# Low part of the queries on ScalarE and GpSimd, and a new order of work on four engines, in a Mamba, cross-attention and experts layer

## Chip, core and metric

The kernel runs on one core of a Trainium2 chip. The core has five engines that run at the same time, each through its own list of instructions in order, and that meet only through semaphores: TensorE (PE, matmuls; PEld is its weight load), VectorE (DVE), ScalarE (ACT), GpSimd (POOL) and SyncE (SP, which starts DMAs). The metric is the time of one execution on the device, in microseconds.

## What is computed

One decoder layer over 16 sequences of 256 tokens with 128 features, each step followed by a residual and a layer norm. All of it is fp32.

```python
def reference(x, ctx, ...):
    x = _layernorm(x + mamba(x))         # conv of 4 taps, silu, dt, B and C by rmsnorm; then for 256 channels x 16 states
                                         # h = dA_t*h + dBu_t over time; y = sum_n h_n*C_n; gate; projection
    x = _layernorm(x + xattn(x, ctx))    # 8 heads of 128; queries from x, 1024 keys from ctx (96 features), shared by all sequences
    x = _layernorm(x + ffn(x))           # 8 experts of width 128, relu squared, the best 2 weighted by sigmoid of the router
    return x
```

## The kernel before

Every sequence passes four stages, and the stages of neighbouring sequences overlap: `run_pipeline` runs `iteration(i)` for i from -3 to 17, with i = 3 to 12 in a hardware loop (`Fori`) and the others written out. In iteration i the scans belong to sequence i + 1 (front part: i + 2 and i + 3), the attention to sequence i, the experts to i - 1. An iteration has eight slots, h = 0 to 7, one per head. What an engine does in a slot, and in which order, is written out by hand in its `iteration`; the engines do nothing out of that order.

The attention folds Wq and Wk into one matrix per head, so that a head's query is 96 x 256 and is multiplied with the context itself. In slot g (a running number of heads) the kernel works on several heads at once: `queries` and the row maximum for head g + 3 (`LEAD`), `rows` for head g + 2, `scores` and `weigh` for heads g and g - 1, `weigh_values` for head g - 2. The steps that matter here:

- `queries` (L485 to L487) puts the query into PSUM bank `gaps`. ACT copies it to `q_hi` (fp32r, L765). DVE subtracts `q_hi` from the PSUM bank and writes the rest, `q_lo` (L1049). Scores are then three fp32r matmuls: hi x hi, lo x hi, hi x lo (L410 to L412).
- For the row maximum, keys are paired. `row_gaps` (L433) writes half differences over the same bank `gaps`, once for each half of the queries (qt = 0, 1); before the first of these, PE waits for `q_lo`, since DVE must have read the bank. ACT takes the absolute value (`half_gap`, L705), `row_sums` (L443) writes the sums, and DVE takes the maximum of their sum (`row_max`, L971). `rows` (L493) turns the maximum into a row, which ACT copies into `q_hi` as a 97th row (L762).
- `scores` writes one of two PSUM banks `st`; ACT's exp (L666) empties it; `weigh` (L420) multiplies the exps with the context. Two heads share a `weigh` bank `gb`; ACT copies it to `g_t` (L768) every second slot. `weigh_values` (L513) and two DVE instructions (L1101, L1108) finish a head.
- The scans: POOL makes the products `db` (L847, `drive`) and ACT the decays `da` (L675, `decay`), in a ring of four; DVE scans (L949), multiplies by C (L957) and adds up (L963), 16 states per sequence, spread over the slots by `SCANS`; `DECAYS` is the same list, one state ahead.
- Once per sequence: y (L1042, slot 6) and its projection (L569), the first layer norm, the transposition (L550, slot 7), then the queries of the next sequence.

POOL cannot get ahead of ACT or DVE where it waits for them: for `sg` (slot 2), `gs` (slot 7), `step_w` and `step_s` (slot 5), x1 and x2 (slot 4).

Of the kernel before, what the change touches and what calls it, by code (L numbers as in the profile page):

```python
# [91 lines left out]
def decoder(nc, d, out):  # L92
    with ExitStack() as ctx:
# [95 lines left out]
        q_lo = sb("q_lo", [CD + 1, HEADS, L], F32R)  # L189
        mx = sb("mx", [128, QT, CD + 2], F32R)  # L190
# [100 lines left out]
        q_hi_ready = sem("q_hi_ready")  # L291
        q_lo_ready = sem("q_lo_ready")
# [84 lines left out]
        def _(pe):  # L377
# [46 lines left out]
            def row_gaps(g, h, qt):  # L424
# [4 lines left out]
                if qt == 0:  # L429
                    pe.wait_ge(q_lo_ready, g + 1)  # L430
                else:
                    pe.wait_ge(spread_ready, QT * g + 1)
# [89 lines left out]
            def iteration(i):  # L522
                jn, jf, js, jx = i + 3, i + 2, i + 1, i - 1
                for h in range(HEADS):
# [5 lines left out]
                    if valid(jf) and h == 3:  # L530
                        pe.wait_ge(xd_sq_ready, jf + 1)
                        pe.wait_ge(mb_drained, front_base(jf) + 3)
                        values_read(g - 2)
                        mm(mb[0:G3, 0:L], group_mean[:, :], xd_sq[:, :], start=True, stop=True).then_inc(mb_full, 1)
                    if valid_head(g + LEAD) and h < HEADS - 1:
                        queries(i, g, h, nh)
                    if valid_head(g):
                        scores(g, hd, 0)
                    if valid(jf) and h == 0:
# [4 lines left out]
                        m.then_inc(mb_full, 1)  # L544
                    if valid(js) and h == 7:
# [5 lines left out]
                        m.then_inc(mb_full, 1)  # L551
                    if valid_head(g):
                        scores(g, hd, 1)
                    if valid_head(g + 2):
                        rows(g + 2)
                    if valid_head(g - 1):
                        weigh(g - 1, (hd - 1) % HEADS, 2, pairs)
                        weigh(g - 1, (hd - 1) % HEADS, 3, pairs)
                    if valid_head(g + LEAD) and h == HEADS - 1:
                        queries(i, g, h, nh)  # L560
                    if experts and (p == 0 or not last(je)):
                        expert_hidden(je, p)
                    if valid(js) and h == 6:
# [7 lines left out]
                        m.then_inc(mb_full, 1)  # L571
                    if valid_head(g + LEAD) and h == HEADS - 1:
                        row_gaps(g + LEAD, nh, 0)
                        row_sums(g + LEAD, nh, 0)
                    if valid_head(g + LEAD) and h < HEADS - 1:
                        row_gaps(g + LEAD, nh, 0)
                        row_sums(g + LEAD, nh, 0)
# [7 lines left out]
                    if valid_head(g):  # L585
                        scores(g, hd, 2)
                    if valid_head(g - 2):
                        weigh_values(i, g, h, hd, pairs)
                    if valid_head(g + LEAD) and h < HEADS - 1:
                        row_gaps(g + LEAD, nh, 1)  # L590
                        row_sums(g + LEAD, nh, 1)
                    if valid_head(g):
                        weigh(g, hd, 0, pairs)
# [9 lines left out]
                    if valid_head(g + LEAD) and h == HEADS - 1:  # L603
                        row_gaps(g + LEAD, nh, 1)
                        row_sums(g + LEAD, nh, 1)
                    if valid_head(g):
                        scores(g, hd, 3)
                    if valid(jx) and h == 4:
                        pe.wait_ge(fb_drained, 6 * jx + 1)
                        for qt in range(QT):  # L610
                            m = mm(fb[:, E * qt:E * qt + E], x2_t[:, 128 * qt:128 * qt + 128], router_w[:, :], start=True, stop=True)  # L611
                        m.then_inc(fb_full, 1)
# [7 lines left out]
                    if experts:  # L620
# [3 lines left out]
                    if valid_head(g):  # L624
                        weigh(g, hd, 1, pairs)
# [585 lines left out]
```

## Time and profile before

| what | us |
|---|---|
| median of 3 runs (1555.21 to 1556.72) | 1555.38 |
| profiled execution | 1555.65 |
| its span, first to last instruction | 1553.8 |
| PE busy | 1350.5 |
| DVE busy | 1291.0 |
| ACT busy | 1004.4 |
| POOL busy | 497.5 |

Busy time is the time in which an engine had at least one instruction running. A matmul's end is modelled, so PE's busy time also holds short stretches in which it only waits for weights. The granted clock is the share of TensorE's full speed (2.4 GHz) that it was given.

### The profile page before, as it was taken

The page shows a single profiled execution, that of the slowest core. Times are in us where ns is not written, and L with a number is a line of the kernel's source. Part 1 is how long each engine was busy: PE and PEld are TensorE (multiplying, and loading weights), DVE is VectorE, ACT ScalarE, POOL GpSimd, SP SyncE. Part 2 cuts the span into 40 slices and gives each one's busy share as a digit, 9 for nine tenths or more (in the row PEclk, how much of TensorE's full clock was granted, in tenths as well). Part 3 has the DMA queues.
Part 4 walks back from the last instruction along what each step waited for, and adds up shares of the span by engine and source line. Part 5 has one row for each costly group of instructions (what it writes and reads, how often), then busy time and mean ns, then how long its engine had stood idle before and what let it go on. Part 6 is the DMA issues. An engine that isn't in the chain of part 4 may idle for free. (4 is left out here: it accounts for less than half of the span.)

```text
span 1553.8 us, 23126 instructions
## 1 busy us (share of the span) xinstructions
PE 1350.5 (87%) x5696; PEld 891.7 (57%) x5696; DVE 1291.0 (83%) x3118; ACT 1004.4 (65%) x2202; POOL 497.5 (32%) x389
## 2 busy tenths in 40 slices
PE   4128999999989989898998989899898999999996
PEld 2014556666565656566565656656565665656664
DVE  4988898989978988897998888899888999987333
ACT  4436767677757767675766767577676767665552
POOL 2653423333232422324242232424232242420000
PEclk9557999999999999999999999999999999999997
DMA  7032111030202103020210202121030212100000
GB/s 236 5 115 76 42 64 49 4 117 4 100 21 82 38 4 113 4 86 34 82 38 17 100 4 82 38 82 34 5 115 4 82 34 83 35 4 1 4 1 7
DMA packets 33920, 79.45 MB, mean 51 GB/s; under 512 B 4864, under 2 KB 16448, under 8 KB 33824
## 3 DMA queue, kind: packets, MB, share of 16 engines
q1 hardware_dynamic: 33376, 78.29, 14.9%
q14 instruction: 75, 0.61, 0.1%
q8 instruction: 21, 0.34, 0.1%
q10 hardware_dynamic: 448, 0.20, 0.1%
HBM read 75.86 MB, written 2.62 MB: 51 GB/s over the span
## 5 line engine op out<-in xcount | busy, mean ns | idle before, releaser
L420 PE MATMUL gb<-p_t,ctx 128*97 128x512 f32 x1024 | 516.4, 606 | 0.0
L847 POOL TENSOR_TENSOR db<-dtu,b_all 128x512 f32<-128x512 f32 x256 | 344.2, 1361 | 177.6 <-DVE state L949 174.8
L949 DVE TENSOR_TENSOR_SCAN state<-da,db 128x512 f32<-128x512 f32 x256 | 349.3, 1364 | 37.2 <-issue 18.5
L666 ACT ACTIVATE p_t<-st 128x512 f32<-128x512 f32 x512 | 300.8, 590 | 88.4 <-PE st L412 88.1
L705 ACT ACTIVATE w<-gaps 128x512 f32<-128x512 f32 x256 | 152.5, 596 | 232.4 <-PE gaps L433 228.3
L410 PE MATMUL st<-q_hi,key_hi 97*128 97x512 f32 x512 | 267.6, 523 | 1.6 <-ACT p_t L666 0.6
L675 ACT ACTIVATE da<-dt,a_neg 128x256 f32<-128x256 f32 (+1 forms) x512 | 229.0, 500 | 5.6 <-DVE state L949 4.4
L433 PE MATMUL gaps<-key_gap,q_hi 96*128 96x512 f32 x256 | 134.3, 525 | 84.9 <-DVE q_lo L1049 83.0
L411 PE MATMUL st<-q_lo,key_hi 97*128 97x512 f32 x512 | 206.9, 404 | 0.0
L420 PEld LDWEIGHTS gb<-p_t,ctx 128*97 128x97 f32 x1024 | 155.3, 168 | 88.2 <-issue 71.3
L412 PE MATMUL st<-q_hi,key_lo 97*128 97x512 f32 x512 | 205.7, 402 | 0.0
L971 DVE CUSTOM_DVE_ANT_0 larger<-sums,w 128x512 f32<-128x512 f32 x256 | 175.8, 687 | 30.1 <-issue 15.6
L957 DVE TENSOR_TENSOR state<-state,c_all 128x512 f32<-128x512 f32 x256 | 177.0, 691 | 12.7
L963 DVE TENSOR_TENSOR ysum<-ysum,state 128x512 f32<-128x512 f32 x256 | 174.9, 683 | 4.6
L433 PEld LDWEIGHTS gaps<-key_gap,q_hi 96*128 96x128 f32 x256 | 51.9, 203 | 147.3 <-issue 105.5
L410 PEld LDWEIGHTS st<-q_hi,key_hi 97*128 97x128 f32 x512 | 99.5, 194 | 51.2 <-issue 34.9
L411 PEld LDWEIGHTS st<-q_lo,key_hi 97*128 97x128 f32 x512 | 100.7, 197 | 42.2 <-issue 30.8
L443 PE MATMUL sums<-key_sum,q_hi 96*128 96x512 f32 x256 | 116.7, 456 | 6.5 <-DVE mx L971 5.9
L412 PEld LDWEIGHTS st<-q_hi,key_lo 97*128 97x128 f32 x512 | 99.0, 193 | 23.8
L894 POOL TENSOR_TENSOR u<-vz,sg 128x512 f32<-128x512 f32 x16 | 20.4, 1276 | 274.7 <-ACT sg L754 274.7
L1049 DVE TENSOR_TENSOR q_lo<-gaps,q_hi 96x256 fp32r<-96x256 f32 x128 | 52.9, 413 | 51.8 <-ACT q_hi L765 50.7
L513 PEld LDWEIGHTS mb<-wvo,g_t 97*128 97x128 f32 x512 | 82.8, 204 | 15.1 <-ACT g_t L768 1.5
(146 smaller groups left out, 2043.7 us busy)
## 6 DMA issues: line engine op xcount, KB each, us to landing
b_all<-bc_rows SPq DMA_DIRECT2D x64, 512.0 KB, 4.3
c_all<-bc_rows SPq DMA_DIRECT2D x64, 512.0 KB, 6.1
x_t<-in_x_t SPq DMA_DIRECT2D x16, 128.0 KB, 2.1
x_tok<-in_x SPq DMA_DIRECT2D x16, 128.0 KB, 2.1
out<-out_tok SPq DMA_DIRECT2D x16, 128.0 KB, 4.4
w<-in_w SPq DMA_DIRECT2D x2, 512.0 KB, 6.8
p_t<-in_wq_t SPq DMA_DIRECT2D x1, 512.0 KB, 6.0
p_t<-in_wo SPq DMA_DIRECT2D x1, 512.0 KB, 7.3
```

Of the source, the lines that this page charges most:

```text
L410: mm(st[c % 2][:, :], key_hi[:, ks], hi, start=True, stop=False)
L411: mm(st[c % 2][:, :], key_hi[:, ks], lo, start=False, stop=False)
L412: mm(st[c % 2][:, :], key_lo[:, ks], hi, start=False, stop=True).then_inc(st_full, 1)
L420: m = mm(gb[0:CD + 1, :], ctx_1[:, kt, :], p_t[:, kt, :, :].rearrange("p a q -> p (a q)"), start=kt == 0, stop=kt == KT - 1)
L433: mm(gaps[:, :], q_hi[0:CD, h, 128 * qt:128 * qt + 128], key_gap[:, :], start=True, stop=True).then_inc(gaps_full, 1)
L666: fn(p_t[:, CH * (h % 2) + c, :, :], st[c % 2][:, :].rearrange("p (a q) -> p a q", a=2), ACT.Exp).then_inc(p_ready, 1)
L675: m = fn(da[:, n % RING, ct, t], dt[:, ct, t], ACT.Exp, scale=a_neg[:, ct, n:n + 1])
L847: tt(db[:, n % RING], dtu[:, :, :], b_all[:, n:n + 1, :].to_broadcast([128, CT, L]), ALU.mult).then_inc(db_ready, 1)
L949: v.tensor_tensor_scan(state[:, :], da[:, n % RING].rearrange("p c t -> p (c t)"), db[:, n % RING].rearrange("p c t -> p (c t)"), 0.0, ALU ...
L957: v.tensor_tensor(states, states, c_all[:, n:n + 1, :].to_broadcast([128, CT, L]), ALU.mult).then_inc(hc_ready, 1)
L963: v.tensor_tensor(ysum[:, :, :], ysum[:, :, :], state[:, :].rearrange("p (c t) -> p c t", c=CT), ALU.add).then_inc(ysum_done, 1)
L971: v.tensor_tensor_reduce(larger[:, KEYS // 2 * qt:KEYS // 2 * (qt + 1)], sums[:, :], spread[:, qt, :], 0.5, LOWEST, ALU.add, ALU.max, mx[: ...
```

## The change

The low part of a query is no longer computed by DVE. ACT copies the query out of PSUM twice, as `q_hi` (fp32r) and as `q_all` (fp32, two buffers in turn), and POOL subtracts the one from the other. PE's first `row_gaps` waits for `q_all` in place of `q_lo`; `scores` still waits for `q_lo`. ACT's second copy waits until the subtraction of the head two before it is done, since it writes the same buffer.

```diff
+        q_all = sb("q_all", [CD, 2, L])
...
                 if qt == 0:
-                    pe.wait_ge(q_lo_ready, g + 1)
+                    pe.wait_ge(q_all_ready, g + 1)
...
                     if valid_head(g + LEAD):
                         act.wait_ge(q_full, g + LEAD + 1)
                         fn(q_hi[0:CD, nh, :], gaps[0:CD, 0:L], ACT.Copy).then_inc(q_hi_ready, 1)
+                        if due(past := g + LEAD - 1):
+                            act.wait_ge(q_lo_ready, past)
+                        fn(q_all[:, nh % 2, :], gaps[0:CD, 0:L], ACT.Copy).then_inc(q_all_ready, 1)
...
+                    if valid_head(g + LEAD):
+                        pool.wait_ge(q_all_ready, g + LEAD + 1)
+                        tt(q_lo[0:CD, nh, :], q_all[:, nh % 2, :], q_hi[0:CD, nh, :].bitcast(F32), ALU.subtract).then_inc(q_lo_ready, 1)
...
-                    if valid_head(g + LEAD):
-                        dve.wait_ge(q_hi_ready, g + LEAD + 1)
-                        v.tensor_tensor(q_lo[0:CD, nh, :], gaps[0:CD, 0:L], q_hi[0:CD, nh, :].bitcast(F32), ALU.subtract) \
-                            .then_inc(q_lo_ready, 1)
```

All other lines of the diff change only the order within a slot. Steps that were one block (the two `weigh` of the head before, `row_gaps` with `row_sums`, POOL's products of a slot) are placed one by one. The orders, with what occurs only in some slots in brackets:

```
PE before  queries (not 7); scores 0; [gate projection, 0] [transpose x1, 7]; scores 1; rows; weigh 2, weigh 3 (head before);
           [queries, 7]; [expert hidden]; [y projection, 6]; row_gaps 0, row_sums 0; [transpose x2, 4]; scores 2;
           weigh_values; row_gaps 1, row_sums 1 (not 7); weigh 0; [u projection, 2]; [gaps 1, sums 1, 7]; scores 3;
           [router, 4]; [dt projection, 3]; [expert outs]; weigh 1; [conv input, 7]
PE after   weigh 2 (head before); scores 0; [gate projection, 0]; [group mean, 3, first before]; queries (not 7); rows;
           [transpose x1, 7]; weigh 3 (head before); scores 1; [queries, 7]; [expert hidden]; row_gaps 0, row_sums 0 (not 7);
           [y projection, 6]; weigh_values (odd slots); [gaps 0, sums 0, 7]; scores 2; row_gaps 1; weigh_values (even slots);
           weigh 0; row_sums 1; [transpose x2, 4]; [u projection, 2]; [expert outs]; weigh 1; scores 3;
           [dt projection, 3]; [router, 4]; [conv input, 7]

ACT before decay; [gs: abs, exp, ln, 6]; [rms, 3]; exp 0; [step_in, 4]; [x1_hi, 7]; [gs exp, 7]; [sg exp, 2]; [gate copy, 0];
           row copy; q_hi; g_t (every second slot); half_gap 0 (not 7); [std, 1]; [x2 copies, 4]; exp 1; [relu];
           [sg: abs, exp, ln, 1]; half_gap 1 (0 in 7); [std, 6]; [square]; decay; exp 2; decay; [xd, 2]; [half_gap 1, 7];
           [step: abs, exp, ln, 4]; [hs, 7]; [std, 3]; [router exp, 4]; exp 3
ACT after  decay; [step_in, 4]; [rms, 3]; exp 0; [x1_hi, 7]; row copy; q_hi; q_all; [gate copy, 0]; [gs: abs, exp, ln, 6];
           g_t (every second slot); half_gap 0 (not 7); exp 1; [sg exp, 2]; [relu]; [sg: abs, exp, ln, 1];
           half_gap 1 (0 in 7); [square]; exp 2; [x2 copies, 4]; decay; [half_gap 1, 7]; [std, 6]; [xd, 2]; [hs, 7]; decay;
           [step: abs, exp, ln, 4]; [gs exp, 7]; [std, 1]; exp 3; [router exp, 4]; [std, 3]

POOL before [gate, 7]; products of the slot, with u (2) and ysum's start in between; [step_w, dt, dtu, 5]; [acc, 4]; [x2_lo, 4]
POOL after  q_lo; [acc, 4]; product; [x2_lo, 4]; [u, 2]; product; product; [ysum's start, 6]; [gate, 7]; [step_w, dt, dtu, 5]

DVE before [norm 2, 2]; [xn, 3]; [x1_lo, 7]; [y, 6]; [gs, 7]; scan; q_lo; [residual and moments, 6]; [norm 1, 4]; read;
           [moments, 1]; [route, 5]; add; row_max 0; [route, 5]; values; scan; [sg, 1]; [moments, 3]; [steps, 5];
           [conv 0, 1 in 0]; read; row_max 1; [norm 0, 6]; add; scan; read; [expert sums]; [conv 2, 3 in 0]; add
DVE after  [xn, 3]; [norm 2, 2]; [x1_lo, 7]; [route, 5]; [norm 1, 4]; [y, 6]; [gs, 7]; scan; [residual and moments, 6];
           [moments, 1]; read; add; row_max 0; [conv 0, 1 in 0]; values; [route, 5]; scan; [moments, 3]; row_max 1; [sg, 1];
           [steps, 5]; read; [expert sums]; add; scan; [conv 2, 3 in 0]; [norm 0, 6]; read; add
```

## Rows read from the trace of the kernel before

**Rows 1.** The page, part 1: busy us, share of the span, instructions.

```profile
PE 1350.5 (87%) x5696; PEld 891.7 (57%) x5696; DVE 1291.0 (83%) x3118; ACT 1004.4 (65%) x2202; POOL 497.5 (32%) x389
```

**Rows 2.** Windows from y to y: length; PE, PEld, DVE, ACT, POOL busy; clock; DMA.

```profile
340.57:426.48 85.91, 80.72 (x356) 53.16 (x354) 79.16 (x195) 61.97 (x137) 30.67 (x25) 1.00 0.16 55
...
699.98:790.97 90.99, 83.38 (x356) 55.07 (x354) 79.38 (x195) 62.02 (x137) 30.59 (x25) 0.96 0.15 51
...
880.55:973.16 92.61, 85.01 (x356) 56.41 (x354) 79.43 (x195) 62.05 (x137) 30.59 (x25) 0.94 0.16 51
1248.28:1334.39 86.11, 80.54 (x356) 53.29 (x354) 79.37 (x196) 61.96 (x137) 30.68 (x25) 1.00 0.16 53
```

**Rows 3.** Waits of the whole span: total us, times, longest.

```profile
PE gaps L433 <- DVE q_lo L1049: 83.0, 73, 3.6
...
DVE state L949 <- issue: 18.5, 9, 2.2
```

**Rows 4.** Timeline of PE in a loop period: start, length, instruction, [idle before, releaser].

```profile
701.88 1.13 PE L569 MATMUL mb<-out_w,y 128*128 128x128 f32 x8 [0.68 <-DVE y L1042]
...
714.02 0.47 PE L433 MATMUL gaps<-key_gap,q_hi 96*128 96x512 f32 x1 [0.56 <-DVE q_lo L1049]
...
728.69 0.76 PE L433 MATMUL gaps<-key_gap,q_hi 96*128 96x512 f32 x1 [2.95 <-DVE q_lo L1049]
...
762.02 0.47 PE L433 MATMUL gaps<-key_gap,q_hi 96*128 96x512 f32 x1 [1.92 <-DVE q_lo L1049]
```

**Rows 5.** Timeline, slot 7: the handover of a query from ACT to DVE.

```profile
712.64 0.38 ACT L762 ACTIVATE q_hi<-sums 1x256 fp32r<-1x256 f32 x1
...
713.04 0.38 ACT L765 ACTIVATE q_hi<-gaps 96x256 fp32r<-96x256 f32 x1
...
713.45 0.42 DVE L1049 TENSOR_TENSOR q_lo<-gaps,q_hi 96x256 fp32r<-96x256 f32 x1 [0.36 <-ACT q_hi L765]
```

**Rows 6.** Timeline of DVE across the loop's jump.

```profile
724.23 0.68 DVE L963 TENSOR_TENSOR ysum<-ysum,state 128x512 f32<-128x512 f32 x1
...
727.00 1.23 DVE L949 TENSOR_TENSOR_SCAN state<-da,db 128x512 f32<-128x512 f32 x1 [2.09 <-issue]
```

**Rows 7.** Windows of 5 us after that jump, columns as in rows 2.

```profile
725.00:730.00 5.00, 2.05 (x10) 1.68 (x9) 2.84 (x4) 1.03 (x2) 1.27 (x1) 0.79 0.00 2
730.00:735.00 5.00, 5.00 (x13) 3.29 (x13) 3.51 (x13) 2.75 (x6) 0.00 (x0) 0.53 0.00 0
```

**Rows 8.** Timeline: y beside a POOL instruction, and the last y.

```profile
699.80 1.28 POOL L880 TENSOR_TENSOR dtu<-dt,u 128x512 f32<-128x512 f32 x1
699.98 1.64 DVE L1042 TENSOR_TENSOR y<-ysum,gate 128x512 f32<-128x512 f32 x1
...
1418.89 0.68 DVE L1042 TENSOR_TENSOR y<-ysum,gate 128x512 f32<-128x512 f32 x1
```

**Rows 9.** Groups by line: operation, shapes, count | busy us, mean ns | idle before, releasers.

```profile
L949 DVE TENSOR_TENSOR_SCAN state<-da,db 128x512 f32<-128x512 f32 x256 | 349.3, 1364 | 37.2 <-issue 18.5 <-POOL db L847 5.0 <-ACT da L675 3.4
...
L666 ACT ACTIVATE p_t<-st 128x512 f32<-128x512 f32 x512 | 300.8, 590 | 88.4 <-PE st L412 88.1
...
L675 ACT ACTIVATE da<-dt,a_neg 128x256 f32<-128x256 f32 (+1 forms) x512 | 229.0, 500 | 5.6 <-DVE state L949 4.4 <-POOL dt L877 1.2
...
L905 POOL TENSOR_TENSOR x_lo<-x_t,x_hi 128x256 fp32r<-128x256 f32 x16 | 11.7, 733 | 63.7 <-ACT x_t L776 63.7
...
L730 ACT ACTIVATE gs<-gs 128x512 f32<-128x512 f32 x16 | 10.1, 630 | 0.5
```

**Rows 10.** Timeline of PE: a score group ends, rows begin.

```profile
738.05 0.39 PE L410 MATMUL st<-q_hi,key_hi 97*128 97x512 f32 x1
...
738.75 0.31 PE L493 MATMUL sums<-ident_r,mx 128*97 128x128 f32 x2
738.90 1.91 PE L420 MATMUL gb<-p_t,ctx 128*97 128x512 f32 x4
```

**Rows 11.** The chain that ended last, late stretch: one weighing (two instructions).

```profile
1469.60 0.86 PE gb L420 x2
```

## What I predicted, and why

> **What bounds the kernel now.** I read the page's busy shares first, then windows cut from one y instruction of VectorE to the next (one y per sequence, so one window is one period), then the waits, then the timeline of a period. PE is busy for 87% of the span, DVE for 83%, ACT for 65%, POOL for 32% [rows 1]. PE is the bound, but DVE is near enough that whichever is behind holds the other. There are two kinds of period [rows 2]. In code that is written out (340.57 to 426.48, and 1248.28 to 1334.39) a period takes 85.9 to 86.1 us, PE is busy for 80.5 to 80.7 of them at full clock, DVE for 79.2 to 79.4, ACT for 62.0, POOL for 30.7. From 426.48 to 1248.28 lie nine periods of the hardware loop: 821.8 / 9 = 91.3 us each. PE's work is the same there, but in the two loop windows it is busy for 83.4 and 85.0, at clock 0.96 and 0.94. So a loop period is about 80.6 of matmuls, 7.6 of PE idling (90.99 - 83.38; 92.61 - 85.01) and about 3 of slow clock.
>
> What PE waits for is one thing above all: the first gap matmul waits for q_lo, which DVE computes, 83.0 us in all [rows 3]. In one loop period its longest waits are 2.95 and 1.92, both for q_lo; y costs 0.68 [rows 4]. The 2.95 has a cause of its own: at the loop's jump DVE stands still for 2.09 us with nothing that the profile shows to wait for, then scans, then serves q_lo [rows 6]; this "issue" wait comes 9 times, 18.5 us [rows 3]. PE shows no such pause. Behind the 2.95 the granted clock falls: 0.79 in the five us that hold the wait, 0.53 in the next five [rows 7], the lower of the two levels (1.2 GHz) for nearly all of these.
>
> **The change, part by part.**
>
> The handover. Where nobody was late, ACT's row copy starts at 712.64, q_hi at 713.04, DVE's q_lo at 713.45, the gap matmul at 714.02 [rows 4, 5]: 1.38 us. With a second ACT copy in place of q_lo it is 0.40 + 0.41 + 0.38 + the same 0.15 of latency (713.45 + 0.42 to 714.02): 1.34. The change of engine alone saves 0.04 where DVE is prompt. What it removes is DVE's lateness, that is nearly all of the 83.0.
>
> The cover on PE. Now a slot has rows, then two value weighings, then (in four slots) the experts' hidden layer, then the gap matmul. Afterwards it has rows, one weighing, one score group, hidden, gap. A weighing takes 0.86 [rows 11], a score group 0.70 and rows 0.15 [rows 10], so cover goes from 1.72 to 1.56. The row copy starts 0.35 to 0.45 after rows do, so the gap matmul can start 1.7 to 1.8 after rows; PE arrives after 0.15 + 1.56 = 1.71. Take 0.05 lost in four slots: 0.2 a period.
>
> ACT. Eight more copies of 0.38 to 0.41 make 3.2: 62.0 becomes 65.2 of about 85, so as a sum it is hidden. In order it isn't everywhere. (a) Slot 7: the hs copy, which waits for PE's last matmul of the slot, now stands ahead of one decay (two instructions of 0.5, 0.9 together), the gate's exp (0.63) and the slot's last exp of scores (0.59) [rows 9]; then follow the next decay 0.9, exp 0.59 and three copies. From PE's last matmul: 0.15 + 0.6 + 0.9 + 0.63 + 0.59 + 0.9 + 0.59 + 1.2 = 5.56. PE meanwhile has weighing, scores, gate projection, queries, rows, weighing, scores, hidden: 0.86 + 0.70 + 0.65 + 0.45 + 0.15 + 0.86 + 0.70 + 0.72 = 5.1 (the small ones by the distance of starts in the timeline). Lost: 0.4. (b) Slots 5 and 6, and 0 where it isn't late already: the experts' output matmuls are moved ahead of a weighing and a score group, and need square, which stands behind half gap, exp, relu, half gap: some 0.45 + 5 x 0.6 = 3.5 after the gap matmul [rows 9] where PE arrives after 3.1. Lost: 0.4 in slot 5 (slot 6 has a larger wait, below), and 0.4 in slot 0 of written-out code. (c) Slot 6: three gate instructions of 0.63 stand between the q copies and the first half gap: the second gap matmul waits about 0.9; this and y share the wait. (d) Slot 2: the exp for u moves behind three copies, g_t, a half gap and an exp, some 3 us; POOL's u (1.28) then ends about 0.65 after PE wants it. (e) Slot 4: ACT has 10 us of work (four exps, two half gaps, three q copies, g_t, a decay, five step instructions, two x2 copies) against PE's 9: 0.4.
>
> DVE. Eight q_lo go, at 0.33 from start to next start: 79.3 - 2.6 = 76.7, and 78.8 with the loop's pause. That is under PE's 80.6, but in order. Slot 0 of the loop: pause 2.09, scan, read, add (2.5 together, 1.14 of it the scan by the starts) and row max still lie ahead of PE's second sum matmul, which now stands after two gap matmuls, a score group, two value matmuls and a weighing. Adding up slots 7 and 0, DVE ends the row max about 4 us after the first gap matmul, PE arrives after 2.8: 1.1 lost, in place of the 2.95. That is shorter than the 1.92 of slot 3, so I take no slow clock behind it. y (slot 6): PE comes to it 0.55 later (a gap and a sum matmul now precede it), but DVE does the experts' sums ahead of it: 1.0, (c) included, against 0.68 now. The short waits of rows for the row max go, since the row max moves ahead of the read-out: 0.3 is kept for such small ones.
>
> POOL. Eight subtractions, 96x256 from SBUF. No row has one; the nearest is the low part of x2, 128x256, 733 ns [rows 9], the other end DVE's 0.42 [rows 5]. I take 0.73, so 5.9 a period on an engine busy for 30.7. q_lo is read two slots after it is made, so POOL may be a slot late: the longest chain ahead of it (step_w, dt, dtu, 4.2 us of work in slot 5, behind DVE's step) ends inside slot 6. Behind its new wait queue the products for the scans; they are one state ahead of DVE, and a subtraction adds 0.73 to them: covered. If that cover is gone, DVE waits up to 0.73 a slot.
>
> A price that isn't covered is that POOL and DVE hold each other up. y takes 1.64 when POOL's dtu starts 0.18 before it, and 0.68 where POOL is done for good [rows 8]. So an instruction of DVE with both inputs in SBUF waits for a POOL one that is under way. Scans (16 a period; 1.23 undisturbed [rows 6], 1.36 on the mean [rows 9]) are such too. A scan that starts within one of eight POOL spans of 0.73 is met 16 x 8 x 0.73 / 85 = 1.1 times a period and loses half a span: 0.4. Bounds: 0, and 8 x 0.73 = 5.8 if every one hits. I take 0.4; POOL's 30.7 us now cost the scans 16 x 0.13 = 2.1, and 5.9 us more in that ratio give 0.4 again.
>
> The Trainium skill speaks against this part of the change ("SBUF — State Buffer", section "Who interferes with whom"): of a VectorE instruction with two SBUF inputs and a GpSimd instruction that reads SBUF, the second to start is blocked for the whole of the first, and q_lo on DVE had one input in PSUM. The y rows agree with it.
>
> Sum, by profiled execution (1555.65; span 1553.8). Loop: PE 80.6; slot edges 0.2, (a) 0.4, slot 0 1.1, (b) 0.4, (d) 0.65, (e) 0.4, y with (c) 1.0, small 0.3: 4.45; POOL 0.4: 85.4. Nine times 91.3 - 85.4 = 5.9: 53. Written-out code: without the 1.1, with 0.4 for slot 0: 84.7 against 85.9 to 86.1, four periods: 5. Ahead of the first full period and at the end, where q_lo waits are some 14 us in all but scans, and later ACT, are the limit: 6. Together 64: 1491.6, and 1491 against the median of the runs, which is 0.3 lower.
>
> **The rivals.**
>
> (1) Lock and order eat more: every subtraction meets a two-input instruction, DVE gains 5.8 of work, 84.6 with the pause, and it, not PE, sets the period at 87 to 88.5. For: y's 1.64, and DVE's 79 of 86. Against: POOL idles two thirds of the time, and the subtraction is short. 9 x 3.5 + 3 = 35: 1520; from 1515 to 1552.
>
> (2) Nearly dense PE: the waits of my slot walk, each 0.4 to 1.0 and worked out with rounded latencies, aren't there. 80.6 + 1.5 = 82.1: 9 x 9.2 + 4 x 3.8 + 10 = 108: 1448. For: each is smaller than a rounding of the three to ten durations in it. Against: DVE's 78.8 must then fit with 3 to spare.
>
> (3) Slower: the second copy makes ACT late in every slot. The place is the first gap matmul: row copy, q_hi, q_all, g_t, half gap and exp are one queue, and each exp of scores behind it frees the PSUM bank that PE's scores and the weighings need. My walk leaves 0.05 a slot; with a delay of d in each of 128 slots the change is a loss from d = 64 / 128 = 0.5. At 0.65 it gives 1491 + 83 = 1574. For: ACT's slots 4, 6 and 7 are each about as long as PE's, and in four slots the exps move behind other work. Against: ACT idles 20 us a period.
>
> (4) It doesn't do what it says: PE's wait for q_lo becomes one for the second copy of the same length, because ACT is as late as DVE was. 1555. For: the handover itself is shorter by 0.04 only. Against: the long waits are DVE's lateness.
>
> **How the numbers follow.** The forecast, 1491, 1470 to 1515 with its own unknowns: 0.47. Rival 1: 0.20. Rival 2: 0.11. Rival 4: 0.05. Rival 3: 0.17. The range leaves out the lower part of rival 2 and most of rival 3: 1452 to 1558. Faster by over 0.2% (3 us, about what a measurement of this kernel can tell from no change): 0.77, from the forecast and rivals 1 and 2, less 0.01 for the end of rival 1. Within 0.2%: 0.06. Slower: 0.17.
>
> **What would show it.** Right: no wait over 1.5 us of PE in a loop period; the loop's period near 85.4 and PE's clock at 0.99 or more there; the "issue" pause of DVE still 2 us, nine times, and behind it a wait of the second sum matmul of about 1 us; ACT busy for 65, DVE for 76 to 77, POOL for 36 to 37 in a period; POOL's subtraction at 0.6 to 0.75. Wrong: gap matmuls that wait for q_all by 0.5 in most slots (rival 3 or 4); scans whose mean grows well over 1.36 (rival 1); or waits in slots 2, 4 and 6 that the walk named and the trace doesn't have (rival 2).

## The result, and the profile after it

The changed kernel takes 1482.98 us (median of 4 runs, 1481.88 to 1483.65) where the kernel before takes 1555.71: a ratio of 0.9531, with an interval of 0.9514 to 0.9548. The forecast was 1491 us. The profiled execution spans 1481.7 us, 72.1 less than before.

The page of the changed kernel, parts 1 and 3; its answer from before is [rows 1]:

```profile
PE 1328.5 (90%) x5696; PEld 873.8 (59%) x5696; DVE 1284.5 (87%) x2990; ACT 1032.0 (70%) x2330; POOL 604.3 (41%) x517
...
q14 instruction: 30, 0.25, 0.1%
```

DVE has 128 instructions fewer, but is busy for only 6.5 us less: 1291.0 before, 1284.5 now. The 128 instructions of q_lo took 52.9 us by their group; since an instruction of DVE starts before the one ahead of it has ended, they kept it busy for about 128 x 0.33 = 42. So some 36 us came back elsewhere on DVE. That is the first thing to explain.

Windows of the changed kernel, columns as in [rows 2]: the nine loop periods together, two single ones, and five us in the third of them:

```profile
419.80:1178.50 758.70, 727.89 (x3188) 479.84 (x3187) 709.18 (x1675) 572.30 (x1306) 336.50 (x289) 0.99 0.17 55
...
504.62:587.83 83.21, 79.81 (x356) 52.68 (x355) 78.07 (x186) 63.58 (x146) 37.73 (x33) 1.00 0.17 55
...
587.83:672.67 84.84, 81.41 (x356) 53.82 (x355) 79.13 (x187) 63.61 (x146) 37.22 (x33) 0.98 0.16 54
...
615.00:620.00 5.00, 3.85 (x12) 2.72 (x13) 4.84 (x18) 0.00 (x0) 0.00 (x0) 0.66 0.00 0
```

A loop period is 758.70 / 9 = 84.3 us where it was 91.3: nine times 7.0 make 63 of the 72 us. PE idles for 3.4 of it (758.70 - 727.89, by 9) where it idled for some 7.6. Three of the nine periods look like the second line, six like the third, 1.6 us longer at clock 0.98. DVE is busy for 709.18 / 9 = 78.8 of 84.3.

Waits of the changed kernel (total us, times, longest), and what PE waits for in the loop period that starts at 587.83:

```profile
PE sums L445 <- DVE mx L987: 37.8, 18, 5.1
...
PE gaps L435 <- ACT q_all L757: 15.8, 32, 1.2
```

```profile
616.15 0.50 PE L445 MATMUL sums<-key_sum,q_hi 96*128 96x512 f32 x1 [2.02 <-DVE mx L987]
...
636.21 1.10 PE L613 MATMUL mb<-u,xp_w 128*96 128x256 f32 x4 [0.32 <-POOL u L910]
...
643.42 0.47 PE L435 MATMUL gaps<-key_gap,q_hi 96*128 96x512 f32 x1 [0.50 <-ACT q_all L757]
...
653.39 0.47 PE L435 MATMUL gaps<-key_gap,q_hi 96*128 96x512 f32 x1 [0.35 <-ACT q_all L757]
```

In place of 83.0 us of waits for q_lo [rows 3] there are 15.8 for ACT's second copy. The longest that is left is 2.02 in slot 0, for the row maximum, and after it the clock is low (0.66 in the window above). DVE's pause at the loop's jump [rows 3, 6] is gone: no "issue" wait stands ahead of the scan, and the instruction queue q14 has 30 packets, 45 = 9 x 5 fewer than on the page of before:

```profile
q14 instruction: 75, 0.61, 0.1%
```

Where DVE's time went, in the groups by line (count | busy us, mean ns | idle before, releaser), and in the timeline of slots 7 and 0 of the same period:

```profile
L965 DVE TENSOR_TENSOR_SCAN state<-da,db 128x512 f32<-128x512 f32 x256 | 396.8, 1550 | 13.1 <-POOL db L859 4.1
...
L873 POOL TENSOR_TENSOR q_lo<-q_all,q_hi 96x256 fp32r<-96x256 f32 x128 | 100.3, 784 | 606.6 <-ACT q_all L757 591.9
```

```profile
599.67 0.83 POOL L873 TENSOR_TENSOR q_lo<-q_all,q_hi 96x256 fp32r<-96x256 f32 x1 [5.71 <-ACT q_all L757]
...
600.47 3.76 POOL L859 TENSOR_TENSOR db<-dtu,b_all 128x512 f32<-128x512 f32 x3
...
602.77 2.54 DVE L965 TENSOR_TENSOR_SCAN state<-da,db 128x512 f32<-128x512 f32 x1
...
608.04 1.28 POOL L892 TENSOR_TENSOR gate<-vz,gs 128x512 f32<-128x512 f32 x1 [3.82 <-ACT gs L833]
...
608.41 2.00 DVE L965 TENSOR_TENSOR_SCAN state<-da,db 128x512 f32<-128x512 f32 x1
...
611.58 1.28 POOL L859 TENSOR_TENSOR db<-dtu,b_all 128x512 f32<-128x512 f32 x1
...
611.97 1.98 DVE L965 TENSOR_TENSOR_SCAN state<-da,db 128x512 f32<-128x512 f32 x1
```

The scan's mean went from 1.364 [rows 9] to 1.550 us, 47.5 us over 256 scans, while the 16 y fell by 10.2 (24.7 to 14.5): together 37, about what came back. POOL idles for 5.71 us until ACT's second copy is there, with three products queued behind, and then runs subtraction and products in a row up to 604.23. The scan of 602.77 ends at 605.31, 1.08 behind the last of them; the scans of 608.41 and 611.97 end 1.09 behind POOL's gate and product. Undisturbed a scan takes 1.23 [rows 6]. The three lose 2.83 us, all ahead of the row maximum for which PE waits 2.02 (the row of 616.15 above). So POOL and DVE do not meet through semaphores alone: an instruction of the one lasts longer while the other works. Nothing waits for the subtraction's result: no wait of PE or ACT for POOL's q_lo is in the trace of this kernel or of 1, 5, 6 and 10 below.

### The profile page after: what moved, and what is told of

Read it like the earlier page. It is cut to its first block, busy times and chain, and to the rows that moved or that the text cites. A ratio compares the mean times of both kernels' runs of the same rounds, so it can differ in the third digit from the quotient of the medians.

```text
span 1481.7 us, 23254 instructions
## 1 busy us (share of the span) xinstructions
PE 1328.5 (90%) x5696; PEld 873.8 (59%) x5696; DVE 1284.5 (87%) x2990; ACT 1032.0 (70%) x2330; POOL 604.3 (41%) x517
## 4 chain that ended last, share of the span: by engine, by line
PE 49%; DVE 27%; issue 10%; ACT 4%; DVEq 1%; ACTq 0%
PE gb L422 17%; DVE state L965 13%; DVE state L973 5%; PE st L412 5%; PE st L413 5%; PE st L414 5%; PE fb L476 3%; PE gaps L435 3%; PE sums L445 3%; DVE ysum L979 3%; PE mb L515 3%; DVE acc L1153 2%; PE mb L576 1%; DVE acc L1103 1%; PE fb L461 1%
## 5 line engine op out<-in xcount | busy, mean ns | idle before, releaser
L422 PE MATMUL gb<-p_t,ctx 128*97 128x512 f32 x1024 | 539.8, 609 | 0.0
L675 ACT ACTIVATE p_t<-st 128x512 f32<-128x512 f32 x512 | 305.0, 596 | 188.4 <-PE st L414 186.8
L965 DVE TENSOR_TENSOR_SCAN state<-da,db 128x512 f32<-128x512 f32 x256 | 396.8, 1550 | 13.1 <-POOL db L859 4.1
L412 PE MATMUL st<-q_hi,key_hi 97*128 97x512 f32 x512 | 368.2, 719 | 0.0
L873 POOL TENSOR_TENSOR q_lo<-q_all,q_hi 96x256 fp32r<-96x256 f32 x128 | 100.3, 784 | 606.6 <-ACT q_all L757 591.9
L859 POOL TENSOR_TENSOR db<-dtu,b_all 128x512 f32<-128x512 f32 x256 | 340.7, 1348 | 8.4 <-DVE state L965 8.3
L445 PE MATMUL sums<-key_sum,q_hi 96*128 96x512 f32 x256 | 138.3, 540 | 37.9 <-DVE mx L987 37.8
L435 PE MATMUL gaps<-key_gap,q_hi 96*128 96x512 f32 x256 | 113.0, 441 | 18.5 <-ACT q_all L757 15.8
L445 PEld LDWEIGHTS sums<-key_sum,q_hi 96*128 96x128 f32 x256 | 49.3, 193 | 97.5 <-DVE mx L987 87.6
L1103 DVE SCALAR_TENSOR_TENSOR acc<-mb,rden,acc 128x128 f32<-128x128 f32 x256 | 78.1, 347 | 7.8 <-POOL acc L878 2.9
```

What stands on the lines that cost most here:

```text
L412: mm(st[c % 2][:, :], key_hi[:, ks], hi, start=True, stop=False)
L422: m = mm(gb[0:CD + 1, :], ctx_1[:, kt, :], p_t[:, kt, :, :].rearrange("p a q -> p (a q)"), start=kt == 0, stop=kt == KT - 1)
L435: mm(gaps[:, :], q_hi[0:CD, h, 128 * qt:128 * qt + 128], key_gap[:, :], start=True, stop=True).then_inc(gaps_full, 1)
L445: mm(sums[:, :], q_hi[0:CD, h, 128 * qt:128 * qt + 128], key_sum[:, :], start=True, stop=True).then_inc(sums_full, 1)
L675: fn(p_t[:, CH * (h % 2) + c, :, :], st[c % 2][:, :].rearrange("p (a q) -> p a q", a=2), ACT.Exp).then_inc(p_ready, 1)
L859: tt(db[:, n % RING], dtu[:, :, :], b_all[:, n:n + 1, :].to_broadcast([128, CT, L]), ALU.mult).then_inc(db_ready, 1)
```

## The experiments

Ratios are against runs of the kernel before on the same chip. "Scan" is the busy time of all 256 scans, "DVE" the page's busy time; the changed kernel and 1 and 5 to 12 have the same 2990 instructions on DVE, so that among them a longer busy time is longer instructions. In 7 and 9 the subtraction is left out, and q_lo is only a second copy of the query; they show where time goes and are not kernels to use.

| kernel | us | ratio, interval | DVE us | scan us |
|---|---|---|---|---|
| before, by chip | 1552 to 1556 | | 1291.0 | 349.3 |
| changed | 1482.98 | 0.9531, 0.9514 to 0.9548 | 1284.5 | 396.8 |
| 1 handover alone | 1646.16 | 1.0579, 1.0543 to 1.0616 | 1352.5 | 396.8 |
| 2 orders alone | 1584.20 | 1.0187, 1.0152 to 1.0221 | 1308.1 | 343.3 |
| 3 before, shifted | 1553.39 | 0.9996, 0.9976 to 1.0015 | | |
| 4 changed, with pause | 1507.16 | 0.9681, 0.9648 to 0.9715 | | |
| 5 handover, subtraction behind | 1614.03 | 1.0391, 1.0368 to 1.0414 | 1304.9 | 401.2 |
| 6 changed, subtraction behind | 1543.67 | 0.9926, 0.9905 to 0.9946 | 1322.6 | 363.1 |
| 7 changed, no subtraction | 1480.26 | 0.9522, 0.9501 to 0.9542 | 1277.6 | 348.3 |
| 8 products first, slots 3 and 7 | 1435.05 | 0.9234, 0.9218 to 0.9249 | 1234.8 | 343.9 |
| 9 handover, no subtraction | 1494.06 | 0.9611, 0.9592 to 0.9630 | 1233.7 | 334.8 |
| 10 handover, POOL as in 8 | 1643.66 | 1.0583, 1.0565 to 1.0602 | 1359.6 | 417.7 |
| 11 products first, slot 7 | 1443.49 | 0.9288, 0.9271 to 0.9305 | 1249.5 | 361.3 |
| 12 products first, all slots | 1440.64 | 0.9281, 0.9263 to 0.9299 | 1252.6 | 362.6 |

### First group: the two halves, and the pause

The theory was the prediction's: the handover carries the gain, by taking q_lo away from a late DVE. The rival: the new orders do.

**1, the handover alone.** ACT's second copy and POOL's subtraction, put into the kernel before with its old order on every engine; the subtraction first in POOL's slot, as in the changed kernel.

```diff
 # ACT, behind the copy to q_hi
+if due(past := g + LEAD - 1):
+    act.wait_ge(q_lo_ready, past)
+fn(q_all[:, nh % 2, :], gaps[0:CD, 0:L], ACT.Copy).then_inc(q_all_ready, 1)
 # POOL, start of a slot
+pool.wait_ge(q_all_ready, g + LEAD + 1)
+tt(q_lo[0:CD, nh, :], q_all[:, nh % 2, :], q_hi[0:CD, nh, :].bitcast(F32), ALU.subtract).then_inc(q_lo_ready, 1)
 # DVE
-v.tensor_tensor(q_lo[0:CD, nh, :], gaps[0:CD, 0:L], q_hi[0:CD, nh, :].bitcast(F32), ALU.subtract)
 # PE, first gap matmul
-pe.wait_ge(q_lo_ready, g + 1)
+pe.wait_ge(q_all_ready, g + 1)
```

> The kernel before, in its old order, with the handover alone: ACT's second copy, POOL's subtraction as the first instruction of a slot, PE's first gap matmul waiting for the second copy. If DVE's lateness in serving q_lo is what cost most (my theory), PE's waits for q_lo (83 us) go, most of the 73 us gained are here, and the time is 1500 to 1525; what is left sits at the second sum matmul, which waits for the row max. If the order does the work (rival), the gap matmul now waits for the second copy about as long and the time is above 1540. In both, DVE's loop body has 16 instructions fewer, so its pause at the loop's jump may go as it did in the changed kernel.

It took 1646 us, 92 more than before. Its waits, and its timeline in slots 2 and 3 of a loop period:

```profile
PE sums L445 <- DVE mx L980: 131.2, 67, 6.0
...
PE gaps L435 <- ACT q_all L770: 11.0, 18, 1.2
```

```profile
797.58 1.28 POOL L852 TENSOR_TENSOR db<-dtu,b_all 128x512 f32<-128x512 f32 x1
...
798.83 1.27 POOL L903 TENSOR_TENSOR u<-vz,sg 128x512 f32<-128x512 f32 x1
...
799.57 4.09 DVE L958 TENSOR_TENSOR_SCAN state<-da,db 128x512 f32<-128x512 f32 x1
...
800.06 2.50 POOL L852 TENSOR_TENSOR db<-dtu,b_all 128x512 f32<-128x512 f32 x2
...
807.52 3.74 POOL L852 TENSOR_TENSOR db<-dtu,b_all 128x512 f32<-128x512 f32 x3
...
808.48 3.06 DVE L1044 SCALAR_TENSOR_TENSOR xn<-xd,norm_w,rms 96x256 f32<-96x256 f32 x1
...
814.89 0.80 PE L445 MATMUL sums<-key_sum,q_hi 96*128 96x512 f32 x1 [5.78 <-DVE mx L980]
```

The wait for q_lo is gone as predicted, and a longer one, for the row maximum, stands in its place. A scan of 4.09 and an xn of 3.06 us (its mean before was 0.48) end 1.1 and 0.3 behind POOL's run; then PE waits 5.78. Against kernel 9 below, the same order without the subtraction, DVE is busy for 118.8 us more: the scans by 62.0, and two groups that take 7.6 and 2.7 us there by 36.7 and 20.6.

```profile
L1044 DVE SCALAR_TENSOR_TENSOR xn<-xd,norm_w,rms 96x256 f32<-96x256 f32 x16 | 44.3, 2766 | 7.1 <-ACT rms L739 7.1
...
L1072 DVE TENSOR_SCALAR den_logit<-ex_logit 128x16 f32<-128x16 f32 x16 | 23.3, 1459 | 3.9 <-ACT ex_logit L835 3.9
```

**2, the orders alone.** The changed kernel with q_lo back on DVE, behind the slot's first scan, PE waiting for q_lo again, and ACT and POOL without their new instructions.

```diff
-fn(q_all[:, nh % 2, :], gaps[0:CD, 0:L], ACT.Copy).then_inc(q_all_ready, 1)
 ...
 scan_part(0)
+v.tensor_tensor(q_lo[0:CD, nh, :], gaps[0:CD, 0:L], q_hi[0:CD, nh, :].bitcast(F32), ALU.subtract)
```

> The changed kernel's order on all engines, with the low part back on DVE right behind the first scan of a slot, and PE waiting for q_lo as before; no second copy, no POOL subtraction. My theory: the gap matmul waits for DVE as it did, DVE's pause at the jump is there again, 1535 to 1565. Rival (the order does the work): 1485 to 1510.

1584 us, 30 more than before; PE waits for q_lo even longer than in [rows 3]:

```profile
PE gaps L435 <- DVE q_lo L1072: 103.8, 84, 3.4
```

Here too POOL holds DVE up, though it has no subtraction: xn has a mean of 1.07 us and x, a normalisation, 0.83, where the kernel before has 0.48 and 0.36, and DVE is busy for 17 us longer. So the theory and its rival fell together: +92 and +30 apart, -73 together.

**3 and 4, the pause.** In 3 the kernel before has 32 small memsets ahead of DVE's work, outside the loop. In 4 the changed kernel has 25 there and two of 0.06 us in each slot of the loop.

```diff
 # 3, DVE's start
+for k in range(32): ms(pad[:, k:k + 1], 0.0)
 # 4, DVE's start, and each slot of the loop
+for k in range(25): ms(pad[:, k:k + 1], 0.0)
+ms(pad[:, 40 + h:41 + h], 0.0)
+ms(pad[:, 50 + h:51 + h], 0.0)
```

> The kernel before with 32 small memsets of DVE at its very start, so that its loop lies 32 instructions further on; nothing else changes. DVE's 2.09 us at the loop's jump went away in the changed kernel, and 45 packets of the queue q14 with them (75 to 30, 5 for each of 9 jumps). If the pause is a matter of where the loop's instructions lie (theory), it can go here too: no issue wait before the first scan, q14 at 30 packets, PE's 2.95 shorter by about 2 and no low clock behind it: 9 x 4 = 36 us, 1515 to 1525. If the pause belongs to the loop's own work or length (rival), 75 packets and 1555 to 1558 (the memsets take 2 us of DVE's start).

> The changed kernel with 25 small memsets of DVE at its start and two of 0.06 us in each slot of the loop, which gives its loop the place and the length that it had before (283 instructions, from number 634). Theory (place and length of the loop's code): DVE's pause of 2 us is back at each jump, q14 has 75 packets, the wait of the second sum matmul in slot 0 grows from 2.04 to about 4, the time is 1500 to 1515. Rival (the pause went for another reason, such as what DVE does first in slot 0): no pause, 1 us a period for the memsets at most, 1483 to 1492.

In 3 nothing changed: the pause is there, 75 packets in q14. In 4 the pause is back, with 75 packets, and the wait of slot 0 grows from 2.0 us to between 3.7 and 4.1 in each of the nine loop periods:

```profile
DVE state L968 <- issue: 23.7, 9, 2.8
```

and 1507.16 - 1482.98 = 24 us are lost. That is an upper bound for the pause, since the sixteen memsets of a period (1.0 us on DVE) are in it. DVE's loop body is 283 instructions in the kernel before and 267 in the changed one, counted in the built programs with waits and register work. All four kernels with 283 have 75 packets in q14 (before, 2, 3, 4), all others 30 or 31 and no such pause; in 2 the wait at the jump is there (2.6 to 2.8, nine times), but the profile puts it down to a product of POOL. Moving the body by 32 did nothing. Whether its length decides or the place where it ends was not separated.

### Second group: where POOL's work stands

Theory A: what the halves lost is POOL's products, held back by the wait for ACT and then run in a row into DVE's scans. B: the old order asks for the row maximum too early, whatever POOL does.

**5 and 6, the subtraction behind the slot's products**, in kernel 1 (there as the last of all in its slot) and in the changed kernel, whose edit is shown.

```diff
-pool.wait_ge(q_all_ready, g + LEAD + 1)
-tt(q_lo[0:CD, nh, :], q_all[:, nh % 2, :], ...)
 drive_part(0)
 ...
 drive_part(2)
+pool.wait_ge(q_all_ready, g + LEAD + 1)
+tt(q_lo[0:CD, nh, :], q_all[:, nh % 2, :], ...)
```

> The handover alone as in the first experiment (old order on all engines), with one difference: POOL's subtraction stands last in its slot, behind the products for the scan, where the first experiment had it first. Theory A: the handover alone lost because POOL waited for ACT's second copy with its products queued behind, and then ran them back to back, which blocked DVE's scan (mean 1.55 us there against 1.36 in the kernel before) and made the row maximum late. Then the scan goes back to 1.34 to 1.42, the waits of the second sum matmul for the row maximum fall from 131 to under 40 us, and the time falls from 1646 to 1480 to 1540. Theory B: the old order asks for the row maximum too early whatever POOL does. Then the scan may shorten, but the waits stay above 90 us and the time stays at 1600 or more.

> The changed kernel with POOL's subtraction moved from ahead of the slot's products to behind them. Theory A: POOL's products are no longer held back by ACT, the scan goes from 1.55 back to 1.34 to 1.42 (about 2.5 us of DVE per loop period), the 2.0 us wait of slot 0's second sum matmul and the dip of the clock behind it go in most loop periods: 1460 to 1475. Theory B: the scans are blocked by whatever POOL runs beside them, wherever the subtraction stands: scan mean 1.50 or more, 1478 to 1490.

A missed twice. 5 gains 32 us on kernel 1, but its scans are no shorter, and PE still waits 97 us for the row maximum: this is what B forecast (what 5 gains is xn, 2.77 to 0.83 us a piece, and den_logit, 1.46 to 0.17). For 6, A and B both missed: it is 61 us slower than the changed kernel. Its groups by line:

```profile
L965 DVE TENSOR_TENSOR_SCAN state<-da,db 128x512 f32<-128x512 f32 x256 | 363.1, 1418 | 13.0 <-POOL db L859 4.1
...
L1047 DVE SCALAR_TENSOR_TENSOR xn<-xd,norm_w,rms 96x256 f32<-96x256 f32 x16 | 41.9, 2616 | 7.1 <-ACT rms L743 7.1
...
L1001 DVE TENSOR_SCALAR x<-res,mean_var,rstd 128x128 f32<-128x128 f32 x32 | 24.4, 801 | 0.0
...
L1012 DVE TENSOR_SCALAR vz<-hs,chan 128x256 f32<-128x256 f32 x32 | 22.0, 728 | 0.8 <-ACT hs L816 0.8
```

The scans did come down, as A said; but POOL now ran beside xn (0.48 us a piece before), x (0.36) and vz (0.41), and these paid. A's "products that don't wait are harmless" is wrong: a product costs what stands beside it in DVE's queue.

**7, the changed kernel without the subtraction.**

```diff
-fn(q_all[:, nh % 2, :], gaps[0:CD, 0:L], ACT.Copy).then_inc(q_all_ready, 1)
+fn(q_lo[0:CD, nh, :], gaps[0:CD, 0:L], ACT.Copy).then_inc(q_lo_ready, 1)
 # POOL
-tt(q_lo[0:CD, nh, :], q_all[:, nh % 2, :], ...)
```

> The changed kernel without POOL's subtraction: ACT's second copy writes the low part's place directly, so the low part is a second copy of the queries (the subtraction is left out, nothing else). POOL has 128 instructions of 0.73 us less and no wait for ACT. Theory A (the place of the wait matters, not the subtraction's own work): the same as the changed kernel with the subtraction behind the products, within 6 us, 1458 to 1475. Rival (the subtraction's own reads block DVE, the lock priced at 0.4 us per period): faster than that kernel by over 8 us. Theory B: 1478 to 1485, scan still 1.50 or more.

1480, no gain over the changed kernel, though 100 us of POOL are gone. The scans are as short as in the kernel before (348.3), and x, vz and xn (1.06) are held in their place:

```profile
L996 DVE TENSOR_SCALAR x<-res,mean_var,rstd 128x128 f32<-128x128 f32 x32 | 25.3, 828 | 0.0
...
L1007 DVE TENSOR_SCALAR vz<-hs,chan 128x256 f32<-128x256 f32 x32 | 25.2, 827 | 0.8 <-ACT hs L814 0.8
```

No forecast fits: A's time missed by 5 us, B's time came without B's long scans, and the kernel is over 8 us faster than 6 only because 6 had become slow. The subtraction's wait also decides when POOL's other work runs; taking it away only moves the meeting.

**8, the first product ahead of the subtraction in slots 3 and 7**, where three products stood behind the wait.

```diff
+if h in (3, 7):
+    drive_part(0)
 pool.wait_ge(q_all_ready, g + LEAD + 1)
 tt(q_lo[0:CD, nh, :], q_all[:, nh % 2, :], ...)
 ...
-drive_part(0)
+if h not in (3, 7):
+    drive_part(0)
```

> The changed kernel with POOL's first product ahead of the subtraction in slots 3 and 7 alone, the two slots whose three products run in a row behind the wait. Theory A: slot 7's blocked scans (2.55 and 2.00 us in the profile of the changed kernel) come down to 1.2 to 1.6, the row maximum of slot 0 is over 1 us earlier, its 2.0 us wait is under 0.8: 1464 to 1478. Theory B: the collision only moves to another scan, the wait stays at 1.5 or more, 1480 to 1488.

1435.05 us: 48 less than the changed kernel, and below A's 1464 to 1478; B's 1480 to 1488 is out. One loop period, and slot 7 of it, for comparison with the timeline of the changed kernel:

```profile
489.78:570.55 80.77, 79.66 (x357) 52.84 (x356) 75.08 (x187) 63.73 (x146) 38.46 (x33) 1.00 0.18 57
```

```profile
501.93 0.83 POOL L875 TENSOR_TENSOR q_lo<-q_all,q_hi 96x256 fp32r<-96x256 f32 x1 [4.75 <-ACT q_all L757]
...
502.72 2.53 POOL L859 TENSOR_TENSOR db<-dtu,b_all 128x512 f32<-128x512 f32 x2
...
505.02 1.31 DVE L968 TENSOR_TENSOR_SCAN state<-da,db 128x512 f32<-128x512 f32 x1
...
509.44 1.23 DVE L968 TENSOR_TENSOR_SCAN state<-da,db 128x512 f32<-128x512 f32 x1
...
510.31 1.44 POOL L895 TENSOR_TENSOR gate<-vz,gs 128x512 f32<-128x512 f32 x1 [5.06 <-ACT gs L833]
...
512.23 1.23 DVE L968 TENSOR_TENSOR_SCAN state<-da,db 128x512 f32<-128x512 f32 x1
```

The three scans of 2.54, 2.00 and 1.98 are 1.31, 1.23 and 1.23. Once the first is short, DVE reaches the second ahead of the gate, and it is the gate that waits (1.44 instead of 1.28). The wait of slot 0 is gone, and with it the low clock. PE idles for 1.1 us of 80.8.

### Third group: the old order again, and the dose

**9, kernel 1 without the subtraction** (the edit of 7 in kernel 1). **10, kernel 1 with POOL's program of kernel 8. 11 and 12, the edit of 8 in slot 7 alone, and in all slots.**

```diff
 # 11 (in 12: without the condition)
-if h in (3, 7):
+if h in (7,):
     drive_part(0)
```

> The handover alone in the old order on all engines, without POOL's subtraction: ACT's second copy writes the low part's place directly, so the low part is a second copy of the queries (the subtraction is left out, nothing else), and POOL's program is the one of before. Theory A: what the handover alone lost is POOL's products moved into DVE's scan (the first experiment: scan mean 1.55 us, xn 2.8 us, and 131 us of waits for the row maximum). With POOL as before the scan is at 1.34 to 1.40 and the handover shows its gain: 1470 to 1525. Rival C: the loss is in the old order of ACT and PE with the second copy in it (queries released early, row maximum late), whatever POOL does: 1560 or more, with the waits for the row maximum still above 80 us.

1494, 60 less than before: with POOL as it was, the handover does gain in the old order. Rival C, and with it theory B, falls for the loss of kernel 1: the waits of PE's sum matmuls for the row maximum are 40 us instead of 131, and 152 us of kernel 1's time come with the subtraction.

```profile
L953 DVE TENSOR_TENSOR_SCAN state<-da,db 128x512 f32<-128x512 f32 x256 | 334.8, 1308 | 19.3 <-POOL db L850 5.0 <-ACT da L677 3.6
```

> The handover in the old order of PE, ACT and DVE, with POOL's whole program taken from the fastest kernel so far (products first in slots 3 and 7, subtraction behind, which gave 1435 with the new orders). Theory A (only POOL's order against DVE's scans matters, the new orders of the other engines carry nothing): 1440 to 1480 and scan mean below 1.40. Rival D: POOL's order fits only the DVE order that it stands beside, so beside the old order the scans are blocked in other places: scan mean 1.45 or more, 1560 to 1640.

1644: rival D, 4 us above its range. The POOL order that is the best beside the new DVE order is as bad as kernel 1's beside the old one. Here the scans, xn (1.66) and the router's comparison (0.29 us a piece in the kernel before) are held:

```profile
L961 DVE TENSOR_TENSOR_SCAN state<-da,db 128x512 f32<-128x512 f32 x256 | 417.7, 1632 | 14.9 <-POOL db L852 4.1
...
L1081 DVE TENSOR_TENSOR above<-prob 128x128 f32<-128x128 f32 x16 | 24.0, 1502 | 0.6
```

> The fastest kernel so far with its edit in slot 7 alone: slot 3 has the subtraction first again. In the changed kernel slot 7 has three blocked scans (2.54, 2.00, 1.98 us) and slot 3 one (2.55 us) per loop period. Theory A with the blocked time as the price: slot 7 takes 2.8 of the 4.1 us of a period, so 1445 to 1455, with slot 3's scan still at 2.5 us. Rival: only slot 7's block reaches PE, by the row maximum of slot 0 (slot 3's has slack): the same as with both, 1433 to 1440.

1443.5: slot 7 is worth 39.5 of the 47.9 us, slot 3 the other 8.4. That is just below A's range and above the rival's. Slot 3's scan is still held, as A had it:

```profile
546.28 2.55 DVE L968 TENSOR_TENSOR_SCAN state<-da,db 128x512 f32<-128x512 f32 x1
```

> The fastest kernel so far (first product ahead of the subtraction in slots 3 and 7, 1435 us) with that edit in all eight slots. If a product that does not wait for ACT is always better placed, the last locked scans (1.50 and 1.67 us in that kernel) go too: 1428 to 1434, DVE below 1234.8 us. If what matters is where a product lands in DVE's order (only slots 3 and 7 had collisions to take away), the other six slots only move products: 1435 to 1460, with new long scans or other long DVE instructions in slots where that kernel has none.

1440.6, and scans of 1.42 on the mean: the other six slots only move products, and lose 6 us to kernel 8. Kernel 8 is the fastest found, and beats both kernels.

**What the table says as a whole.** Sorted by DVE's busy time, the kernels of each order are almost sorted by their time. New orders: 1234.8, 1249.5, 1252.6, 1277.6, 1284.5, 1322.6 us of DVE give 1435, 1443, 1441, 1480, 1483, 1544. Old order: 1233.7, 1304.9, 1352.5, 1359.6 give 1494, 1614, 1646, 1644. One us by which POOL holds DVE up costs 1.24 us from kernel 8 to 6, and 1.28 from 9 to 1; between neighbours it is anything from under 0.4 to 1.7, so that the place of a meeting counts, and not only its length. Where DVE is held up least, the new orders are 59 us faster than the old one (9 to 8). One way from the kernel before to the changed one is then -60 by the handover (before to 9; the pause that vanished is in it), -59 by the orders (9 to 8), and +48 by the meetings of POOL and DVE that the change leaves (8 to changed). The three need not be the same in another order: 9 leaves the subtraction out, and the orders alone, with q_lo on DVE, lost 30.

## Why the prediction came out where it did

The forecast was 8 us too high. That it came so near is in part luck: some of its steps missed in opposite directions. Of its own signs of being right several failed: a wait of PE over 1.5 us is there, DVE's pause is gone, and DVE is busy for 78.8 us a period and not 76 to 77. And the sign of rival 1 came, a mean of the scans well over 1.36.

- **The handover takes DVE's lateness away from PE: right.** 83.0 us of waits became 15.8. That these waits are the gain, and the orders only a cost: wrong. Kernel 1 has none of them and loses 92 us, because the row maximum is late in their place; kernel 9, without the subtraction, gains 60. The prediction gave the earlier row maximum only the short waits of rows, and put nothing on what POOL does to it.
- **POOL and DVE hold each other up, 0.4 us a period: the term that failed.** The scans grew by 47.5 / 16 = 3.0 us a period. The estimate let eight spans of 0.73 fall at random on 16 scans. But it isn't the subtraction that hits. Its wait gathers the products behind it, which were covered before, into runs of up to four, and a scan often waits for the end of the run. The prediction had named the products as queued behind the wait, and priced them as covered. Its bound of 5.8 held for this kernel by its number alone, since it counts subtractions: kernel 1's DVE is busy for 118.8 / 16 = 7.4 us a period more than kernel 9's.
- **The rule of the Trainium skill** ("SBUF — State Buffer", "Who interferes with whom") that spoke against the change applies: the second to start is blocked. Slot 7 shows both sides of it, the scan held by POOL in the changed kernel, and POOL's gate held by the scan in kernel 8.
- **DVE's pause stays: wrong.** It went, and kernel 4 prices it at 24 us at most. So with the pause, as forecast, the time is up to 1507 and not 1491; the two misses on DVE hid each other. DVE's forecast of 78.8 a period (76.7 and the pause) is the 78.8 measured, made of 76 and held scans. The Trainium skill ("Runtime: NRT & Kernel Launch", "Instruction fetch mechanics") says that a taken branch whose target isn't in the window of two pages must fetch it. The five packets a jump in q14 agree with a fetch; that the target lay outside the window, and why it doesn't now, no run here shows.
- **Slot 0, 1.1 us for the row maximum and no slow clock behind it: right place, too small.** 2.02 to 2.04 in all nine periods, by held scans and not by the pause; in six of them the clock falls behind it, 1.6 us more.
- **The slot walk.** (d) 0.65 is 0.32; (e) 0.4 is 0.35, with 0.50 a slot earlier that was not named; (a), (b) and y with (c), 1.8 together, aren't there. y is short, 0.82 instead of the 1.64 of [rows 8], as it now meets only the last 0.27 of POOL's dt (from 586.80, 1.30 long, beside the y of 587.83). Here rival 2 had it: most of these small waits, worked out with rounded latencies, aren't there.
- **The busy times:** ACT 572.30 / 9 = 63.6 (65 forecast), POOL 37.4 (36 to 37), the subtraction 0.78 (0.73).
- **The rivals.** 4 and 3 fell: the waits for q_all are short, and ACT isn't late. Rival 1 had the right lock at twice its price, with the subtraction as what hits and not the products. Rival 2's 1448 is nearly what kernel 8 reaches once rival 1's mechanism is taken away.

By loop period: 85.4 forecast, of it 80.6 of matmuls and 4.85 lost; 84.3 measured, of it 79.8 of matmuls at full clock, 1.1 of slow clock and 3.4 of waits, 2.0 of these in slot 0. The nine of them gave 63 us where 53 were forecast, and all the rest 9 where 11 were.

## What to carry to other kernels

When a step moves to an engine that shares a lock with a busy one, price the whole queue of that engine, not the step: a wait at its head gathers what stands behind it into one run, and a run can hold the other engine to its end. After such a move, list the instructions of the busy engine whose mean grew, and look in the timeline what ran beside them; one product moved ahead of the wait in two slots of eight gave 48 us here. And undo a change by halves before saying which half carries it: here each half alone, as it was built, is a loss, and the handover gains once POOL's part of it is left out.

## What the runs showed of the hardware that was not expected

- A waiting scan often doesn't get in between two POOL instructions that stand in a row. The scan of 602.77 began to wait during POOL's second of three products, and did its 1.08 us of work only behind the third, at 604.23. But it can: in slot 2 of the same period a scan works right behind POOL's u, and it is the products behind u that take 3.43 instead of some 2.5 us. Of the scans that waited while one POOL instruction ended and the next stood right behind it, 32 in the changed kernel's trace waited on and 20 got in; in the kernel before it was 1 and 19. What decides it no run here shows.

```profile
634.88 1.28 POOL L910 TENSOR_TENSOR u<-vz,sg 128x512 f32<-128x512 f32 x1 [0.27 <-ACT sg L781]
...
635.56 1.68 DVE L965 TENSOR_TENSOR_SCAN state<-da,db 128x512 f32<-128x512 f32 x1
...
636.11 3.43 POOL L859 TENSOR_TENSOR db<-dtu,b_all 128x512 f32<-128x512 f32 x2
```

- VectorE instructions with one full-size input are held too: the normalisation x (TENSOR_SCALAR) went from 0.36 to 0.80 us, vz from 0.41 to 0.73 in kernel 6, and den_logit, which reads one small tensor and adds a constant, from 0.17 to 1.46 in kernel 1. By the Trainium skill ("SBUF — State Buffer", "Who interferes with whom") tensor_scalar can enter a mode that takes the port pair shared with GpSimd; the longer means fit that, but that these instructions ran in this mode no run here shows.
- A wait of 2.02 to 2.04 us on PE, in the same slot of nine loop periods with the same work, was followed by a lower granted clock in six periods and not in the other three (0.72 to 0.73 and 1.00 in the six us from 1.3 ahead of its end).
- A loop of 283 instructions on DVE pauses for 2.1 (before) to 2.6 us (kernel 4) at each jump on the mean, one of 267 not at all. Whether the length or the place decides was not separated.
